# One table of steps, set anew: the order in which four layers of a graph network share a core

**Profiler page.** How to read it: one execution, slowest core, us unless ns; L and a number is a source line. 1 busy time by engine, 2 the same in 40 slices (tenths; PEclk the granted TensorE clock), 3 DMA queues, 4 the chain that set the end, 5 groups by cost and what they waited for, 6 DMA issues and landing times.

```text
span 1357.9 us, 30718 instructions
## 1 busy us (share of the span) xinstructions
PE 1243.5 (92%) x11728; PEld 1074.6 (79%) x11728; DVE 959.6 (71%) x2115; ACT 551.9 (41%) x1058; POOL 499.2 (37%) x633
## 2 busy tenths in 40 slices
PE   5699999999999999999999999999999999999776
PEld 4578888788888878887888888878888887888665
DVE  4787676777767677776777777677776767777653
ACT  2344353443534344353444435344353534335221
POOL 2325252442624234261433525244262424425130
PEclk9899999999999999999999999999999999999897
DMA  6000101001010100101010010100101010010000
GB/s 199 21 20 21 36 2 40 15 19 35 11 44 0 39 15 19 35 0 39 15 39 15 19 35 0 39 15 20 34 19 35 0 39 19 0 36 2 20 1 16
DMA packets 43873, 34.93 MB, mean 26 GB/s; under 512 B 19319, under 2 KB 38717, under 8 KB 43838
## 3 DMA queue, kind: packets, MB, share of 16 engines
q1 hardware_dynamic: 43112, 34.04, 8.1%
q10 hardware_dynamic: 726, 0.40, 0.2%
HBM read 26.05 MB, written 8.39 MB: 25 GB/s over the span
## 4 chain that ended last, share of the span: by engine, by line
PE 63%; DVE 22%; issue 9%; ACT 4%; DMA 1%; DVEq 0%; POOL 0%; SPq 0%; ACTq 0%; POOLq 0%
PE bank L891 15%; PE bank L892 14%; PE bank L893 14%; PE bank L1067 5%; DVE x L681 4%; DVE hT_lo L605 3%; PE bank L984 3%; PE bank L959 3%; PE bank L1125 2%; DVE stats L670 2%; PE bank L1011 2%; PE bank L887 2%; DVE smax L713 2%; DVE x L822 2%; DVE yw L833 1%
## 5 line engine op out<-in xcount | busy, mean ns | idle before, releaser
L411 POOL TENSOR_SCALAR var<-mv 128x2 f32<-128x2 f32 (+1 forms) x192 | 42.5, 221 | 683.0 <-DVE mv L674 683.0
L681 DVE TENSOR_SCALAR x<-x,mv,rstd 128x256 f32<-128x256 f32 x256 | 129.7, 553 | 30.0 <-POOL rstd L414 29.9
L503 ACT ACTIVATE hT_hi<-bank 128x512 fp32r<-128x512 f32 x160 | 88.7, 600 | 142.6 <-PE bank L1011 116.2
L414 POOL TENSOR_TENSOR rstd<-var,negh 128x2 f32<-128x2 f32 (+1 forms) x192 | 127.1, 662 | 16.0
L605 DVE TENSOR_TENSOR hT_lo<-bank,hT_hi 128x512 fp32r<-128x512 f32 x160 | 102.9, 683 | 35.0 <-ACT hT_hi L503 30.6
L515 ACT ACTIVATE v<-bank 64x256 f32<-64x256 f32 x256 | 96.8, 378 | 56.5 <-PE bank L893 53.5
L670 DVE BATCH_NORM_STATS2 stats<-x 128x6 f32<-128x256 f32 x256 | 96.4, 419 | 4.4
L520 ACT ACTIVATE prob<-prob 128x512 f32<-128x512 f32 x64 | 40.5, 633 | 127.7 <-DVE prob L715 127.7
L456 POOL TENSOR_TENSOR prob<-prob,srec 128x512 f32<-128x512 f32 x64 | 66.8, 1044 | 65.5 <-DVE srec L723 65.5
L503 ACT ACTIVATE qT<-bank 128x512 f32<-128x512 f32 x64 | 38.3, 598 | 129.0 <-PE bank L893 129.0
L670 DVE BATCH_NORM_STATS2 stats<-r 128x6 f32<-128x512 f32 x64 | 44.5, 695 | 57.2 <-ACT r L503 57.2
(11 more groups left out here) (206 smaller groups left out, 3932.9 us busy)
## 6 DMA issues: line engine op xcount, KB each, us to landing
xTin<-in_x_t SPq DMA_DIRECT2D x32, 256.0 KB, 2.9
xin<-in_x SPq DMA_DIRECT2D x16, 512.0 KB, 3.7
out_x<-x SPq DMA_DIRECT2D x32, 256.0 KB, 2.3
adjA<-in_adj SPq DMA_DIRECT2D x16, 128.0 KB, 2.7
adjB<-in_adj SPq DMA_DIRECT2D x32, 64.0 KB, 3.0
r<-in_wqkv SPq DMA_DIRECT2D x2, 512.0 KB, 9.1
x<-in_wqkv SPq DMA_DIRECT2D x1, 512.0 KB, 10.7
x<-in_w_out SPq DMA_DIRECT2D x1, 512.0 KB, 11.0
```

Of the source, the lines that this page charges most:

```text
L414: pool.tensor_tensor(rstd[layer][:, lo:hi], var[layer][:, lo:hi], negh[:, lo:hi], ALU.pow).then_inc(SEM[f"rstd{n}"], 1)
L503: act.activation(dst, src[:, :], func, **kw).then_inc(SEM[ready], 1)
L681: ins = dve.tensor_scalar(x[:, t, :], x[:, t, :], mv[layer][:, t, 0:1], rstd[layer][:, t:t + 1], ALU.subtract, ALU.mult)
```

**Old kernel.**

- median of three runs: 1361.08 us
- profiled execution: 1359.72 us
- its span: 1357.9 us
- PE busy: 1243.5 us, 92% of the span
- DVE busy: 959.6 us, 71%
- ACT busy: 551.9 us, 41%
- POOL busy: 499.2 us, 37%
- mean granted clock of TensorE: 0.986
- steps of the table: 80

**Reference program.**

```
x = layernorm(x + attention(x, nodemask, adj))        # layer 0: 8 heads of 64, softmax + 0.33 adj + 0.33 exp(-adj)
x = layernorm(x + relu([x, mean over neighbours] @ W)) # layer 1
x = layernorm(x + hypergraph(x, adj))                  # layer 2: conv, relu, layernorm, conv, + x
x = layernorm(x + gated_similarity(x, adj))            # layer 3: gate by degree, sigmoid(QK), s = QK QK^T * adj, two products
```

**Modification.** The 80 lines of the table are put into another order. No line is added, dropped or altered, and no function changes. Since the banks follow from the table, they change with it.

```
-    ("B", "turn1", 0), ("B", "turn1", 1), ("A", "k", 1), ("B", "graph_a", 0), ("C", "scale3", 0), ("A", "k", 2),
-    ("B", "graph_b", 0), ("B", "graph_m", 0), ("A", "mask", 0), ("A", "k", 3), ("B", "agg", 0), ("B", "agg", 1),
-    ("B", "graph_c", 0), ("A", "mixmat", 0), ("A", "score", 0), ("A", "shift", 0), ("B", "graph_d", 0),
-    ("A", "shift", 1), ("B", "mean", 0), ("B", "mean", 1), ("A", "v", 0), ("B", "scale1", 0), ("A", "v", 1),
-    ("A", "v", 2), ("A", "soft", 0), ("A", "soft", 1), ("B", "spread", 0), ("B", "spread", 1), ("A", "v", 3),
-    ("B", "up", 0), ("B", "up", 1), ("B", "up", 2), ("B", "up", 3), ("A", "score", 1),
-    ("B", "turn_h", 0), ("B", "turn_h", 1), ("B", "turn_h", 2), ("B", "turn_h", 3), ("B", "gate", 0),
-    ("A", "shift", 2), ("A", "shift", 3), ("N", "split", 0), ("A", "turnp", 0), ("A", "turnp", 1),
-    ("B", "down", 0), ("A", "soft", 2), ("B", "down", 1), ("A", "soft", 3), ("A", "pv", 0), ("B", "hyper", 0),
-    ("A", "pv", 1), ("B", "hyper", 1), ("N", "split_low", 0), ("B", "gated", 0), ("A", "turnp", 2), ("A", "turnp", 3),
-    ("B", "gated", 1), ("A", "out0", 0), ("A", "pv", 2),
-    ("B", "turn3", 0), ("B", "turn3", 1), ("A", "pv", 3), ("A", "norm0", 0), ("N", "q", 0), ("B", "qk", 0), ("B", "qk", 1),
-    ("A", "scale0", 0), ("A", "out0", 1),
-    ("B", "sim", 0), ("A", "norm0", 1), ("N", "q", 1), ("N", "q", 2), ("A", "scale0", 1), ("B", "turn_s", 0), ("N", "q", 3),
-    ("B", "agg3", 0), ("B", "agg3", 1), ("N", "k", 0), ("B", "out3", 0), ("B", "out3", 1),
+    ("A", "k", 1), ("B", "graph_a", 0), ("C", "scale3", 0), ("B", "turn1", 0), ("A", "mask", 0), ("B", "turn1", 1),
+    ("A", "k", 2), ("B", "graph_b", 0), ("B", "graph_m", 0), ("A", "k", 3), ("B", "agg", 0), ("A", "mixmat", 0),
+    ("B", "agg", 1), ("A", "score", 0), ("A", "shift", 0), ("B", "graph_c", 0), ("A", "shift", 1), ("B", "mean", 0),
+    ("B", "mean", 1), ("B", "graph_d", 0), ("A", "v", 0), ("B", "scale1", 0), ("A", "v", 1), ("A", "soft", 0),
+    ("A", "soft", 1), ("A", "v", 2), ("B", "spread", 0), ("B", "spread", 1), ("A", "v", 3), ("B", "up", 0),
+    ("B", "up", 1), ("B", "up", 2), ("B", "up", 3), ("B", "turn_h", 0), ("B", "turn_h", 1), ("B", "gate", 0),
+    ("B", "turn_h", 2), ("B", "turn_h", 3), ("A", "shift", 2), ("A", "score", 1), ("A", "shift", 3), ("A", "soft", 2),
+    ("A", "turnp", 0), ("B", "down", 0), ("A", "turnp", 1), ("A", "soft", 3), ("B", "down", 1), ("B", "hyper", 0),
+    ("A", "pv", 0), ("A", "pv", 1), ("B", "hyper", 1), ("A", "turnp", 2), ("A", "turnp", 3), ("B", "gated", 0),
+    ("A", "out0", 0), ("B", "gated", 1), ("N", "split_low", 0), ("N", "split", 0), ("A", "pv", 2), ("A", "pv", 3),
+    ("B", "turn3", 0), ("B", "turn3", 1), ("A", "norm0", 0), ("N", "q", 0), ("B", "qk", 0), ("B", "qk", 1),
+    ("A", "out0", 1), ("B", "sim", 0), ("N", "q", 1), ("N", "q", 2), ("B", "turn_s", 0), ("N", "k", 0),
+    ("A", "norm0", 1), ("A", "scale0", 0), ("B", "agg3", 0), ("B", "agg3", 1), ("A", "scale0", 1), ("B", "out3", 0),
+    ("B", "out3", 1), ("N", "q", 3),
```

**Effect.** Faster: a run takes 2.7% less time than it did.

The changed kernel takes 1324.59 us (median of four runs, 1324.24 to 1325.2); the kernel before, run beside it, 1360.84 us (1360.09 to 1361.57). The ratio is 0.9734, with a 95% interval of 0.9717 to 0.9751. The prediction said 1330.

The account below looks back on a forecast made before the run. TensorE bounds it, busy 76.28 of an 80.46 us round. Losses of 4.9 become 2.5, gain taken as 2.3; thirteen rounds give 29.9, round 2 1.0: 1359.7 to 1328.8, plus 1.36 for the median, 1330 (range 1322 to 1340).

Parts of the forecast that it names:

- graph_a: PE's wait for DVE's edge, 1.77 us a round, falls to at most 0.1, covered by q 3 and k 1.
- mixmat: PE's wait for DVE's mj near the round's start, 1.07 us a round, falls to 0.05.
- pv 0: PE's wait for ACT's pT, 0.42 us a round, goes, covered by hyper 0 and an earlier pT.
- The start of the round: At mask, turn1 and agg: xin's sum holds DVE's scalings; new losses 0.6 at agg 0, 0.3 at agg 1.
- turn_h: After up 3, with score 1 gone from between, the copy of its last tile is uncovered: new loss 0.52 us.
- out3: After agg3, with k 0 no longer between them: new loss of 0.39 us a round, read from round 16.
- turn3: PE's wait for DVE's gated yw falls from 1.65 to 0.65 us a round, pv 3 before it; split_low's hold stays.
- The ends: Outside the thirteen full rounds: round 2 gains 1.0 us, rounds 16 and 17 together 0.
- 1, DVE wins the port: Rival: no wait at the round's start, 12 us more gain, 1318 us; chance 0.16.
- 2, new waits twice as long: Rival: waits at turn_h, out3 and turn3 twice those forecast, 1.56 us a round more, 1350 us; chance 0.12.
- 3, idle that only moves: Rival: DVE's queue at the start held by another whole xin, 2.36 us, gain gone, 1360 us; chance 0.05.
- 4, xin's load late: Rival: bhT, graph_c and mean wait behind POOL's late xin; slower, 1374 us if at T + 11; chance 0.07.

Follow-up runs that it names:

- experiment 2: The changed kernel with the table's last 14 entries, from out0 1 on, back in the old order; 1337.68 us, ratio 0.9838 to the kernel before.
- experiment 3: The changed kernel with POOL's sum of xin issued later, behind bhT and after DVE has written mix; 1308.07 us, ratio 0.9608 to the kernel before.
- experiment 6: The old table with only its start (to graph_d) and its end (from out0 1) in the new order; 1345.61 us, ratio 0.989 to the kernel before.
- experiment 1: The changed kernel with pv 3 put back behind turn3 1; 1341.88 us, ratio 0.9875 to the kernel before.
- experiment 4: The changed kernel with ACT's split moved behind turnp 1 and POOL's split_low behind soft 3; 1314.96 us, ratio 0.967 to the kernel before.
- the kernel with all three edits: The changed kernel with xin's sum later, split and split_low earlier, and turnp 0 ahead of turn_h; 1291.24 us, ratio 0.9496 to the kernel before.

**Why the prediction was right, and where it was lucky.**

**What bounds.** Right: PE's busy time moved by 0.4% (1243.5 to 1238.9), and the time went where PE had idled.

**graph_a, mixmat, pv 0.** Right: all three waits are gone from the full rounds, but for the 0.1 at graph_a; experiment 2 shows that q 3 and k 1 together are the cover. The 0.42 for pv 0 was right by luck: the 5.9 us in 14 waits hold one of 3.1, which is round 1's, so that a full round's bracket was 0.22; by starts (due at 601.42 + 0.11, came at 601.91) the loss was 0.38.

**The start of the round.** The mechanism is right (experiment 3), the size is not: 1.37 us at agg 0 and agg 1, for 0.9 forecast. By the prediction's own clock, T = k 1's start = 623.28, agg 0 was to start at T + 7.05 and started at T + 7.31: turn1's low part ended 0.12 later than reckoned, at 630.45, and PE started 0.14 behind it. But PE was also ready sooner, at T + 6.14 and not T + 6.46, and that comes from the next step. (One sum of this part does not come out: mi and mj behind T + 7.05 end at 7.05 + 0.66 + 0.33 = T + 8.04, not 7.95. That would have added 0.1 at mixmat. There was no loss there: mj ended at T + 8.08, and PE, behind an agg 0 that was itself late, reached mixmat at T + 8.37.)

**graph_m.** Not seen. From k 2 to agg 0 PE takes 3.57 us (625.85 to 629.42); I had carried over 3.99 from the old order (642.15 to 646.14), and the difference is the wait for meanA. The change takes this wait away, and agg 0 at once takes the time back, since it starts when DVE is done, however early PE comes. So a gain and a loss of the same 0.4 us were both missing, and the round came out at 2.25 us for 2.3: the sum was closer than its terms, and that is luck. The changes between kinds of product, which the prediction left out, also nearly cancel (experiment 6).

**turn_h, out3.** 0.52 and 0.40, for 0.52 and 0.39. The prices taken from rounds 16 and 17, where the cover had always been missing, held to a hundredth in place.

**turn3.** 0.75 for 0.65, and the hold by split_low as foreseen (2.65 us). That pv 3's place is also worth 0.3 us of changes between kinds of product (experiment 1) was not in the sum.

**The ends.** The term that was mis-sized: 1.0 us forecast, 5.2 measured. By starts of graph_a, the head is 2.0 us shorter (79.62 to 77.60), round 2 1.5, round 16 1.2, the tail 0.5. The cuts do not part the same work: turn1 of round 2, 0.79 us of PE, lies in the old head and behind the cut in the changed kernel, and turn1 of round 17 has gone into the tail in the same way, so that up to 0.8 of the head's 2.0 is only moved. In round 1 the split no longer stands ahead of ACT's copies of pT, and pv 0 waits 2.04 us instead of 3.08; that is 1.0 of the head. What is left, 0.2, is less than the set-up scatters: in experiment 1, whose steps up to there are the same, the first graph_a comes at 77.16. Part of the ends may be TensorE's clock: by windows its mean granted clock, as a share of the upper of its levels (2.4 and 1.2 GHz), was 0.94 in the old head and 0.89 in the new one, 0.98 and 1.00 in round 16, 0.86 and 0.82 in the tail. Rounds 2 and 16 stay open row by row.

**Rivals.** 1, DVE wins the port: false, xin held the third scaling in every full round; what its case would have been worth is shown by experiment 3. 2, new waits twice as long: false at turn_h, out3 and turn3. 3, idle that only moves: false, though the place it named is the one that was under-priced. 4, xin's load late: false; POOL starts the sum at 626.93, right behind meanA, and graph_c has no wait.

**What to carry to other kernels.**

Where one engine sets the time, a new order is priced joint by joint: when that engine arrives and when its operand is there. Take the loss from the spacing of starts and not from the idle brackets (one of five losses here had no bracket), and take the price of a cover that goes from a first or last round that never had it. When the joint hangs on DVE, look at what POOL runs beside it: moving two POOL passes to stretches where DVE reads PSUM or takes the norm's statistics gave 28.9 us here, nearly as much as the new order's 36, but one of them first needed a place in which no one queued behind it.

**What the hardware showed.**

In these traces a scaling on DVE that starts within 0.11 us behind a wide POOL pass takes as long as that pass: 1.17 us beside 1.04 of meanA, 2.48 beside 2.44 of xin, 0.40 with none. It waits for one pass and not for a run of them: in gated, two scalings of 1.37 and 1.36 stood beside split_low's two passes of 1.29 and 1.31. Where DVE starts first, POOL seems to be the one that waits: in round 1 of the changed kernel DVE's mi starts at 19.63 and keeps its 0.73 us, and xin, started at 19.72, takes 2.91.

DVE instructions that read PSUM kept their times, 0.67 to 0.69 us in the kernel before; so in experiment 3, where three lie beside xin (626.18 to 628.56). The norm's statistics, which read SBUF, kept theirs too: a pair of them took 0.75 us beside split_low in experiment 4 and 0.76 with POOL idle in the changed kernel.

```profile
626.53 0.68 DVE L716 TENSOR_REDUCE smax<-bank 128x8 f32<-128x512 f32 x1
627.25 0.69 DVE L718 TENSOR_TENSOR prob<-bank,smax 128x512 f32<-128x512 f32 x1
627.86 0.68 DVE L781 TENSOR_TENSOR gmat<-bank,dn 128x512 f32<-128x512 f32 x1
```

I had not expected how little a moved POOL pass costs elsewhere: in the kernel with all three edits POOL is as busy as before (31.15 us a round, for 30.97), and in the full rounds nothing is left of the losses at agg and turn3 that its passes had caused.
